# A four-layer graph network kernel: where VectorE's last stage of an edge block stands among the steps of its slot

## The diff under test

In the list of VectorE's stages, `project` moves one place back. `in_stream` runs stage 0 ahead of the slot's first step and stage k + 1 behind step k, so VectorE's `project` stands behind the slot's fourth step, in place of the third. A block that runs without steps, at the start, runs all of its stages one after the other, as before. The lists of the other engines are the same.

```diff
@@ scatter_and_sum, VectorE @@
                 rank(0, 0)
-                in_stream(dve, [nothing, prepare, rank_next, project], beside, open_batch, step,
+                in_stream(dve, [nothing, prepare, rank_next, nothing, project], beside, open_batch, step,
                           lambda: [count(NG - 1, NT - 2), flush(NG - 1, NT - 3), count(NG - 1, NT - 1), flush(NG - 1, NT - 2),
                                    flush(NG - 1, NT - 1)])
```

## The program it belongs to

```python
h = relu(layernorm(x)); x = x + segment_sum(exp(-edge_weight)[:, None] * h[dst], src)              # layer 0
h = relu(layernorm(x)); x = x + relu(segment_mean(h[src], dst) @ W + b)                            # layer 1
h = relu(layernorm(x)); x = x + relu(cat(h, segment_sum(edge_attr, src)) @ W1 + b1) @ W2 + b2      # layer 2
h = relu(layernorm(x))                                                                             # layer 3
msg = relu(cat(h[dst], edge_attr) @ W1a + b1a) @ W1b + b1b
x = x + relu(cat(h, segment_mean(msg, src)) @ W2a + b2a) @ W2b + b2b
```

## The kernel as it stood

| | |
|---|---|
| median of 3 runs | 2092.47 us (2080.3 to 2102.55) |
| the profiled execution, its time | 2091.05 us |
| its span in the profile | 2089.4 us |
| mean granted clock of TensorE | 0.872 |
| busy: PE, DVE, ACT, POOL | 1708.0, 1178.1, 1061.1, 1109.9 us |
| blocks beside steps | about 225 to 1377 us of the span |
| steps alone, behind the last block | to about 1500 us |

### One profiled run, no edit

How to read it: one execution, slowest core, us unless ns; L and a number is a source line. 1 busy time by engine, 2 the same in 40 slices (tenths; PEclk the granted TensorE clock), 3 DMA queues, 4 the chain that set the end, 5 groups by cost and what they waited for, 6 DMA issues and landing times. The chain is left out here.

```text
span 2089.4 us, 56604 instructions
## 1 busy us (share of the span) xinstructions
PE 1708.0 (82%) x17883; PEld 1413.4 (68%) x17883; DVE 1178.1 (56%) x3508; ACT 1061.1 (51%) x2694; POOL 1109.9 (53%) x1006
## 2 busy tenths in 40 slices
PE   3773788887888887888787878898888689999987
PEld 0663676776767676767676767777677577777774
DVE  7544455445545455545454545555444778988871
ACT  0111555555655565556565655587411256666652
POOL 0677787777777777777777777720000022222220
PEclk8555889889999899989998999999887599999996
DMA  8227444444544454445444544443371199999980
GB/s 93 54 49 153 125 132 128 129 125 119 136 130 119 117 139 131 123 122 137 122 126 120 137 126 129 129 117 99 141 277 49 35 280 294 304 309 302 294 269 17
DMA packets 317717, 309.99 MB, mean 148 GB/s; under 512 B 114160, under 2 KB 271469, under 8 KB 315836
## 3 DMA queue, kind: packets, MB, share of 16 engines
q1 hardware_dynamic: 219803, 170.35, 30.6%
q0 software_dynamic: 73200, 69.98, 13.7%
q10 hardware_dynamic: 24497, 66.84, 9.0%
HBM read 226.26 MB, written 79.84 MB: 147 GB/s over the span
## 5 line engine op out<-in xcount | busy, mean ns | idle before, releaser
L675 POOL DMA_INDIRECT sorted_rows<-rowbuf,posbuf x825 | 1013.9, 1229 | 360.9 <-issue 301.6
L737 ACT ACTIVATE weighted<-one_hots,window 128x125 f32<-128x125 bf16 x1300 | 421.0, 399 | 409.5 <-DVE one_hots L1126 408.9
L1005 PE MATMUL ps_mat<-by_src,weighted 128*125 128x125 f32 x2600 | 401.0, 302 | 196.5 <-ACT by_src L739 195.9
L1005 PEld LDWEIGHTS ps_mat<-by_src,weighted 128*125 128x125 f32 x2600 | 349.2, 209 | 241.2 <-ACT by_src L739 227.6
L1676 POOL DMA_DIRECT2D window<-sorted_rows x150 | 82.8, 552 | 423.5 <-issue 236.5
L899 DVE TENSOR_SCALAR_CACHE_REDUCE counts<-ps_mat 128x250 bf16<-128x250 f32 x325 | 136.2, 419 | 283.2 <-ACT mat L722 282.9
L1650 ACT ACTIVATE by_src<-src_hot 128x500 f32<-128x500 bf16 x325 | 216.7, 674 | 141.0 <-PE ps_msg_t L1626 98.4
L789 DVE TENSOR_SCALAR rowbuf<-ps_x 125x384 f32<-125x384 f32 (+1 forms) x150 | 78.0, 520 | 327.9 <-PE ps_x L956 327.9
L1126 DVE TENSOR_TENSOR one_hots<-iota,keys_of_windows 128x1000 bf16<-128x1000 f16 x325 | 220.5, 678 | 32.1 <-issue 25.3
L993 PE MATMUL ps_sums<-by_src,window 128*64 128x125 f32 x2600 | 219.0, 294 | 0.0
L1626 PE MATMUL ps_msg_t<-by_src,msg 128*64 128x125 f32 x2600 | 210.6, 283 | 0.0
(11 more groups left out here) (259 smaller groups left out, 2076.1 us busy)
## 6 DMA issues: line engine op xcount, KB each, us to landing
window<-sorted_rows SPq DMA_DIRECT2D x650, 99.0 KB
window<-sorted_rows SPq DMA_DIRECT2D x500, 97.5 KB, 4.4
key_row<-key_rows ACTq DMA_DIRECT2D x77, 384.0 KB, 5.6
ea<-in_edge_attr_dram SPq DMA_DIRECT2D x75, 308.0 KB
count_ring<-counts SPq DMA_DIRECT2D x12, 1600.0 KB, 9.3
counts<-counts ACTq DMA_DIRECT2D x39, 384.0 KB
window<-sorted_rows POOLq DMA_DIRECT2D x150, 97.5 KB, 4.5
key_row<-key_rows ACTq DMA_DIRECT2D x26, 512.0 KB, 6.1
```

The lines of the kernel that those rows point to most:

```text
L675: nc.gpsimd.indirect_dma_start(g["rows"], bass.IndirectOffsetOnAxis(ap=posbuf[j][:, t:t + 1], axis=0), rowbuf[j][:, t, :], None).then_inc( ...
L737: nc.scalar.activation(weighted[:, q % RING, t, :], hot[:, q % RING, OF_DST, 0:NP, t], ACT.Copy, scale=window[:, f % 2, i, t // 2, t % 2, ...
L1005: nc.tensor.matmul(ps_mat[slot3(q)][0:NP, 0, w * NP:(w + 1) * NP], weighted[:, q % RING, 2 * w + j, :], by_src[:, q % RING, 2 * w + j, :], ...
```

## Forecast, written ahead of the run

The prediction took GpSimd's 16.9 us a block as the floor, so only its posbuf waits could be won: 2092 - 36 = 2056 us, with a range of 2036 to 2090 us.

## Timing with the edit

New time over old: 0.985, so faster.

The changed kernel takes 2055.47 us, the median of 4 runs (2045.61 to 2066.38), against 2086.39 us before beside it: a ratio of 0.985, 95% interval 0.980 to 0.990. The profiled executions have spans of 2089.4 and 2044.0 us; these are one execution each, and single runs of either kernel lie up to 20 us and more apart.

What follows compares the result with a forecast made beforehand.

Steps and rivals of the forecast that it cites:

- They fit into the 4.10 us.: In VectorE's wait before ps_x: the fourth step's one-hots, a count and a sum fit, so posbuf comes about as early.
- The way to the slower side: Step ahead of VectorE's project delays posbuf 1.5 us; GpSimd waits 50 us, 2142 us; slower by over 1%: 0.09.
- GpSimd's 16.9 us a block is the floor.: GpSimd's 11 scatters of 1.229 us with 0.31 us of issue each take 16.9 us a block, limiting the gain.
- 130 us of gain: TensorE's slot shrinking by about 2 us over 66 slots would be 130 us; little of it reaches the end.
- 36 us off the waits: Of GpSimd's 54.8 us of posbuf waits, about 10 is issue that stays; 44 can be won, 36 taken off.
- waits that remain: GpSimd's waits where a new set of windows must first land or the loop turns over; no separate size given.
- The slot of 15.8 us: TensorE's time for four steps, 804.65 to 820.45 us, set beside GpSimd's 16.9; expected to shrink to about 14.

## Review

### Why the prediction was right

**The main cause.** The change lets VectorE make the one-hots of a slot's fourth step while it would only have stood waiting for `ps_x`, TensorE's products of the block. TensorE's slot shortens: from one reading of `ps_x` to the next it is 13.2 us in the median, in place of 17.1, and 13.15 in place of 15.38 in the short slots that the prediction went by. Blocks are then ready in time for GpSimd, whose waits for `posbuf`, the positions that VectorE works out last for a block, fall from 54.8 to 9.6 us; its last scatter ends 40.4 us earlier, and the kernel goes from 2086.39 to 2055.47 us, a ratio of 0.985 (0.980 to 0.990).

**It is mainly the one-hots.** With the one-hots alone put ahead, and the count and the sum left behind the reading, the kernel took 2055.61 us, in time the whole gain, and its last scatter ended 35.4 us earlier than before. With the count and the sum alone put ahead it took 2080.45 us, a ratio of 0.997 (0.993 to 1.001), and its last scatter ended 12.7 us earlier. So what TensorE lacked above all was weighed one-hots.

**"They fit into the 4.10 us."** They do: VectorE still waits 2.08 us before ps_x in the slot shown, so the reading still waits for TensorE and for nothing of its own. Only in 3 of the 68 readings from 180 us on did it not wait at all. The way to the slower side, that `posbuf` would come later wherever VectorE is the late one, did not open: GpSimd's waits shrank instead of growing.

**"GpSimd's 16.9 us a block is the floor."** This step, 11 scatters with their issue, kept the forecast from 130 us of gain (2 us in each of 66 slots), and it held. GpSimd's scatter was 1.229 us before and 1.228 after, with about 0.31 us of issue between two. With one scatter more for each block, the old and the new order of VectorE's stages ended their last scatter at 1439.79 and 1439.86 us: the same, so that the shorter slot is worth nothing there. In the changed kernel those 75 scatters, about 115 us at 1.53 us each, moved the last scatter by 104.9 us. (As whole times that pair took 2147.75 us in the old order and 2162.26 us in the new; in the profiled pair the difference arises in the last stage, 43.5 us long at a granted clock of 0.70 and 57.9 us at 0.50.)

**Where the rest of TensorE's gain went.** It went back into waiting, for windows of sorted rows. In this program these are read only once the blocks that they need have landed, and blocks land at GpSimd's pace: SyncE's queue, which loads the windows, waited 226.7 us for GpSimd's count of landed blocks, in place of 141.3. VectorE's wait for windows rose from 28.8 to 213.2 us, and TensorE's wait for weighed one-hots stayed at 198 us (195.9 before), in 68 pieces in place of 123, up to 17.0 us long in place of 7.6.

**TensorE's clock.** From 300 to 1300 us the granted clock was 0.90 in both profiles, so no faster clock overall made the gain. Within a slot it takes part. Before, behind the 2.57 us that TensorE stood for the fourth step, the step's eight matmuls took 2.04 us (granted clock 0.55 from 820.4 to 824.0 us); after, with no wait, they took 1.14 us (1.00 from 839.10 to 852.25 us). Not every such wait had slow matmuls behind it: after one of 2.16 us they took 1.14 us. After the change low stretches are still there: behind an idle time of 10.12 us, while VectorE waited for a window, eight such matmuls took 2.01 us, and the granted clock was 0.50 from 812.7 to 820.0 us. How much of the shorter slot is the clock's was not tried.

**The size.** Predicted was 36 us off the waits, out of at most 44; 8 us were left for waits that remain, and 9.6 us remained. GpSimd's waits for `posbuf` fell by 45.2 us, of which 7.0 us came back as ordinary issue (233.7 to 240.7 us), 38 us in all, and its last scatter came 40.4 us earlier. So the term was sized well. Against the median of 2092.47 us that the prediction started from, 2055.47 us is 37 us less; against the runs beside it, 31 us. Single runs of either kernel spread over 20 to 26 us, so it is luck that the time came within 1 us of the 2056 us forecast.

**What was loose in it.** The slot of 15.8 us that was set against GpSimd's 16.9 is a short one. Six slots in a row before, from the reading at 800.38 us to that at 904.64 us, take 17.4 us on average, and so do all from 222 us on. One of the six has a fifth step; in another VectorE stands 3.96 us ahead of its one-hots, for nothing that the profile shows; and behind some of TensorE's waits its matmuls are slow. A slot of 15.8 us alone would not have made GpSimd wait at all. On average, then, TensorE's side was the slower pace before the change, by about 0.5 us a block, and GpSimd is the slower one only since. Over 65 slots that is an estimated 32 us, near what was won. The forecast did not hang on the 15.8 us, because its sum was taken from GpSimd's own waits.

**What the busy shares say.** The Trainium skill, in "Perfetto Trace Analysis", section "Identifying the Most-Contended Engine", takes occupancy to find the engine that limits. The same section of the Trainium skill says that TensorE's matmul share is no good measure of how close that engine is to its peak. Here GpSimd was busy for 77% of 300 to 1300 us before and 80% after, and TensorE's matmuls for 82% in both, so busy time alone would have named TensorE after the change too. GpSimd's 80% is already full: 197.1 us of the 1000 are the issue ahead of its 654 scatters, 0.30 us each. That TensorE had room at 82% the slots show, 13.2 us where nothing holds them, against GpSimd's 16.9 us a block.

### What to carry to other kernels

Before the program lets an engine wait for a product, give it the work that others wait for and that needs nothing from that product; here 0.7 us of one-hots moved ahead of a wait of 4 us shortened TensorE's slot by 2 us and more. Then cap the gain by the next pace: count how long the engine behind (here GpSimd) really waits. Here that sum, about 45 us, and not the slot's gain times the slots, 130 us, was what could reach the end. And take a pace from many slots, not from one: the one read here was 1.6 us shorter than the average. An engine that shows 80% busy can be the limit when issue time stands between its instructions, as GpSimd here.

### What the runs showed of the hardware

The last stage, 153 matmul instructions, took 43.5 us at a granted clock of 0.70 in one execution and 57.9 us at 0.50, TensorE's lower level of 1.2 GHz throughout, in another. TensorE stood idle just before the stage in both, for 11.0 us ahead of the first and 11.4 us ahead of the second. The six profiled executions fall into two groups: 43.4 to 43.9 us in four of them, among them the kernel before and the changed one, and 57.9 to 58.0 us in two. What decides between the two is not shown. A difference of 14 us between two executions can thus arise in a stage that the change does not touch, and stage ends compared in the trace tell more than whole times.

One indirect DMA of 125 rows held GpSimd for 1.23 us on average, with 0.30 us of issue ahead of it, in both kernels; sending 75 more of them moved the end of the stage by 104.9 us.
